# Column terms of layer 0's operand loaded as 32 rows, with the maxima's row written after them

### Which function is being tuned?

```python
attn = jnp.einsum('bqd,bkd->bqk', q * SCALE, k)
rel_h = jnp.einsum('bhwc,hkc->bhwk', r_q, Rh)
rel_w = jnp.einsum('bhwc,wkc->bhwk', r_q, Rw)
attn = attn.reshape(b * NH, h, w, h, w) + rel_h[:, :, :, :, None] + rel_w[:, :, :, None, :]
attn = jax.nn.softmax(attn.reshape(b * NH, hw, hw), axis=-1)
out = jnp.einsum('bqk,bkd->bqd', attn, v)
```

### Which lines change?

The two transfers of column terms (`W_HI` and `W_LO`) of each half of `qs` move 32 rows instead of 31. The thirty-second row of `W_HI` lands on row 31, where the maxima go, so ScalarE now waits for all 17 loads of a pair before it issues the maxima's two transfers, for every pair of layer 0; before, it waited once per image for the spill of the terms. The thirty-second row of `W_LO` lands on row 63. The one-time loads of the constant key rows are cut in two pieces of 16 and 15 rows.

```diff
         w_hots = hots[HS:2 * HS - 1, :]
-        loads += [(il[a:a + WS - 1, :], w_hots) for a in (W_HI, W_LO)]
+        loads += [(il[a + i:a + j, :], w_hots[i:j]) for a in (W_HI, W_LO) for i, j in ((0, 16), (16, WS - 1))]
...
                 for c in range(2):
-                    sp.dma_start(qs_raw[W_HI:W_HI + WS - 1, slot, c], scr_rel[R_W_HI:R_W_HI + WS - 1, heads]).then_inc(done, 16)
-                    sp.dma_start(qs_raw[W_LO:W_LO + WS - 1, slot, c], scr_rel[R_W_LO:R_W_LO + WS - 1, heads]).then_inc(done, 16)
+                    sp.dma_start(qs_raw[W_HI:W_HI + WS, slot, c], scr_rel[R_W_HI:R_W_HI + WS, heads]).then_inc(done, 16)
+                    sp.dma_start(qs_raw[W_LO:W_LO + WS, slot, c], scr_rel[R_W_LO:R_W_LO + WS, heads]).then_inc(done, 16)
...
-                if layer == 0 and p == 0:
-                    act.wait_ge(spill_rel, upto("spill_rel", it, ms, 0))
+                if layer == 0:
+                    act.wait_ge(pair_in[p % 2], upto(("pair_a_in", "pair_b_in")[p % 2], it, "attn0", PAIR_LOADS * (p // 2 + 1)))
```

### What does the profiler show before the change?

How to read it: one execution, slowest core, us unless ns; L and a number is a source line. 1 busy time by engine, 2 the same in 40 slices (tenths; PEclk the granted TensorE clock), 3 DMA queues, 4 the chain that set the end, 5 groups by cost and what they waited for, 6 DMA issues and landing times.

```text
span 2507.6 us, 25019 instructions
## 1 busy us (share of the span) xinstructions
PE 1803.3 (72%) x8928; PEld 721.0 (29%) x8928; DVE 1223.2 (49%) x2526; ACT 1072.7 (43%) x1375; POOL 294.8 (12%) x191
## 2 busy tenths in 40 slices
PE   1445566678757887579876787679875797776868
PEld 0012222233312432124322343224321243223324
DVE  5533365425644466335654266444663456552542
ACT  1123533445334643347333463346433473345443
POOL 4002000401004010120004010030101200010000
PEclk7577768889879998789888898789987899888988
DMA  6212451163222551243511642225512434210300
GB/s 135 86 54 70 78 143 55 48 117 83 81 60 61 85 132 50 53 96 68 123 54 48 114 107 61 55 62 84 130 46 57 81 82 120 55 52 25 63 14 7
DMA packets 72149, 187.77 MB, mean 75 GB/s; under 512 B 21689, under 2 KB 23354, under 8 KB 65465
## 3 DMA queue, kind: packets, MB, share of 16 engines
q1 hardware_dynamic: 68184, 179.39, 31.2%
q10 hardware_dynamic: 3840, 6.79, 1.3%
HBM read 114.83 MB, written 58.20 MB: 69 GB/s over the span
## 4 chain that ended last, share of the span: by engine, by line
SPq 32%; PE 29%; DMA 13%; DVE 10%; issue 9%; ACT 5%; ACTq 1%; POOL 0%; DVEq 0%
SPq L483 9%; SPq L485 8%; PE psT L832 5%; PE psT L687 4%; PE psS L658 4%; DMA qs<-negr 4%; DMA qs<-scr_rel 4%; SPq L488 4%; PE psS L846 4%; PE psOM L709 3%; DMA lb<-ot 3%; SPq L449 3%; SPq L450 3%; SPq L491 3%; DVE mrow L1503 2%
## 5 line engine op out<-in xcount | busy, mean ns | idle before, releaser
L1087 ACT ACTIVATE probs<-psT 128x1024 f32<-128x1024 f32 (+7 forms) x768 | 623.1, 836 | 859.7 <-PE psT L687 513.2
L1401 DVE TENSOR_REDUCE mx<-psS 128x1 f32<-128x512 f32 (+3 forms) x1152 | 688.9, 641 | 614.2 <-PE psS L658 513.9
L687 PE MATMUL psT<-qs,ks 128*128 128x512 f32 x768 | 379.8, 576 | 363.6 <-issue 172.1
L658 PE MATMUL psS<-ka,qa 128*128 128x512 bf16 x768 | 332.3, 443 | 40.2 <-DVE mx L1401 23.3
L687 PEld LDWEIGHTS psT<-qs,ks 128*128 128x128 f32 x768 | 160.9, 224 | 450.0 <-issue 276.4
L690 PE MATMUL psT<-qr,kr 97*128 97x512 bf16 (+3 forms) x576 | 205.3, 385 | 66.4 <-DMA qr<-negb 65.5
L709 PE MATMUL psOM<-probs,v 128*32 128x512 f32 x1536 | 233.7, 632 | 11.8 <-ACT probs L1087 11.8
L832 PE MATMUL psT<-xf,w1s 97*128 97x512 f32 x384 | 185.6, 617 | 2.1 <-DVE mrow L1503 1.8
L846 PE MATMUL psS<-probs,w2s 128*96 128x512 f32 x384 | 180.7, 596 | 0.8 <-ACT att L1146 0.8
L1530 DVE TENSOR_TENSOR qs<-psOM,qs 32x768 fp32r<-32x768 f32 x128 | 121.8, 952 | 119.0 <-ACT qs L1121 117.1
L658 PEld LDWEIGHTS psS<-ka,qa 128*128 128x128 bf16 x768 | 77.1, 104 | 356.3 <-DVE mx L1401 277.2
(11 more groups left out here) (162 smaller groups left out, 1766.9 us busy)
## 6 DMA issues: line engine op xcount, KB each, us to landing
scr_rel<-qs SPq DMA_DIRECT2D x16, 1536.0 KB, 12.7
qs<-scr_rel SPq DMA_DIRECT2D x96, 248.0 KB
qs<-scr SPq DMA_DIRECT2D x144, 128.0 KB
scr<-split SPq DMA_DIRECT2D x24, 576.0 KB, 4.7
qr<-scr SPq DMA_DIRECT2D x48, 192.0 KB, 7.7
scr<-kr SPq DMA_DIRECT2D x24, 384.0 KB, 8.7
ks<-scr SPq DMA_DIRECT2D x72, 128.0 KB
qa<-scr SPq DMA_DIRECT2D x32, 192.0 KB, 5.5
```

What stands on the lines that cost most here:

```text
L658: last = mm(bank[:, 0:n], q[0:rows, h, t * P:(t + 1) * P], k[0:rows, h, kc * HALF:kc * HALF + n], start=True, stop=not diagonal)
L687: last = mm(o[:, a:b], ks[:, p % 2, hh, keys], qs[:, p % 2, kt // 2 % 2, hh, a:b], start=True, stop=True)
L1087: A(probs[:, n % 4, q0:T], psT[:, t_slot(ts, m), q0:T], ACT.Exp).then_inc(t_free, 1)
L1401: V.reduce_max(mx[layer][:, p % 2, (h % 2) * NT + t, kc:kc + 1], psS[:, s_bank(st, fill), 0:max_cols(layer, t, kc)], AX).then_inc(s_free, 1)
```

### How fast was the old version?

| | before |
|---|---|
| median of 3 runs | 2505.99 us (2505.09 to 2507.34) |
| the profiled execution | 2509.41 us, span 2507.6 us |
| granted TensorE clock, mean | 0.854 |
| TensorE (PE) busy | 1803.3 us, 72% |
| VectorE (DVE) busy | 1223.2 us, 49% |
| ScalarE (ACT) busy | 1072.7 us, 43% |
| SyncE's queue (q1) | 179.39 MB, 31.2% of 16 DMA engines |
| chain that ended last | SPq 32%, PE 29%, DMA 13%, DVE 10%, issue 9%, ACT 5% |

### What was expected?

Layer 0's TensorE was taken to be bound by transfers; about 245 us from three waits plus some 35 us from smaller ones gave 2506 - 280 = about 2226 us, predicted as 2225 us, range 2165 to 2310 us.

### What happened to the run time?

New time over old: 0.8483, so faster.

| | before | after |
|---|---|---|
| median of 4 runs | 2506.66 us | 2127.72 us (2125.24 to 2130.47) |
| span of the profiled execution | 2507.6 us | 2127.6 us |
| granted TensorE clock, mean | 0.854 | 0.915 |
| PE busy | 1803.3 us | 1741.9 us |

The ratio is 0.8483, with a 95% interval of 0.8459 to 0.8506. The direction was as forecast.

The account below looks back on a forecast made before the run.

Parts of the forecast that it names:

- 31 rows are not spread over the DMA engines as 32 would be: SyncE's 31-row transfers in layer 0: read as poorly spread, about 25 GB/s against 121 GB/s for a 128-row transfer.
- A pair's load shrinks from over 50 us to about 20: Loads of a pair in layer 0: at the 128-row transfer's rate 256 KB take about 2 us, shortening the whole load.
- The late start of a pair whose loads are not in ("issue"): TensorE's start of a layer 0 pair with late loads: 172.1 us, 130 back; first image's 34.5 us keeps part.
- ScalarE's wait for the gathers: Gathers stuck behind loads on SyncE's queue: ScalarE stands 114.1 us, TensorE with it 93.4 us; 70 us expected back.
- The maxima's row: Maxima's row in flight together with layer 0's loads: 74.0 us of waiting, 45 expected back, a short transfer remaining.
- Some 35 us more from smaller waits and from matmuls that run slowly after a long idle: Beyond the three large waits: some 35 us back from smaller waits on late rows and slow matmuls after long idles.
- ScalarE's new wait should find the loads landed: ScalarE's added wait for a pair's loads before sending the maxima: loads should already be in; no size given.
- The three large waits: Late pair starts, standing for stuck gathers, and the maxima's row: together about 245 us expected back.

### Why the prediction had the cause right and the size wrong

**The main cause of the outcome.** Each 31-row transfer of column terms ran on a single DMA engine; with 32 rows each runs on sixteen. Before, a stretch in which one of them drained shows 6.3% of sixteen engines in use, at about 26 GB/s, and the same share stands in the trace from 519 to 526 us, where TensorE stood before a third pair; after, the stretch of a load shows all sixteen in use at 161 GB/s. With 31 rows put back in the changed kernel it took 2532.84 us, slower than before; with each 31-row transfer cut into 30 rows and one, and nothing else changed, the kernel before fell to 2113.97 us. So neither the 32nd row nor the new order of the maxima nor the cut of the constant key rows brings the gain; the spreading does. With it TensorE's idle time before the scores of layer 0 fell by 319.6 us and its busy time by 61.4 us, which is the whole gain. The forecast took back too little of the waits, and of the slow matmuls behind them: that is the step that failed.

**"31 rows are not spread over the DMA engines as 32 would be": right.** It was read from one issue of 10.20 us for 248 KB beside a 128-row transfer that moved 121 GB/s. The Trainium skill (DMA: Bandwidth & Descriptors, "Why a DMA increments its semaphore by 16 and not by 1") gives the rule behind it: the transfer takes the largest number of engines, up to 16, that divides the slowest dimension (longer than 1) of both its source and its destination, so that a prime number of rows above 16 leaves one. The traces agree: 31 rows used one engine, and 30 rows, which that rule puts on 15, gave the full gain. The count of packets under 512 B on the page of the profile shows the same, first for the kernel before, then with each 31-row transfer cut into 30 rows and one:

```profile
DMA packets 72149, 187.77 MB, mean 75 GB/s; under 512 B 21689, under 2 KB 23354, under 8 KB 65465
```

```profile
DMA packets 73589, 187.79 MB, mean 89 GB/s; under 512 B 23128, under 2 KB 24793, under 8 KB 66904
```

The second has 1439 small packets more. There are 96 such transfers. If each engine that takes part leaves one small packet, 16 packets (15 and one) where there was one make 96 x 15 = 1440; the count shows the sum of 16, not how it is split. That each engine that takes part writes its own completion is also what that section of the Trainium skill says.

**"A pair's load shrinks from over 50 us to about 20": right.** A third pair's load took 56.7 us before (first issue at 470.35 us, the pair's start at 527.02 us). After, the issues of the same load end after about 7 us and the sixteen engines are full for some 20 us; the pair starts without idle at 418.21 us, 40 us after the first issue, when TensorE is done with the pair before.

**The late start of a pair whose loads are not in ("issue"), 172.1 us, 130 expected back: the step that failed most.** The wait vanished from TensorE's list altogether, 42 us more than forecast. The prediction held back these 42 us for the first image, to which it gave 34.5 us. That was a misreading. The first image had two such waits in the kernel before, here for 80 to 200 us of the span (us in total, times, longest us):

```profile
PE psT L687 <- issue: 56.7, 2, 34.5
```

Of these 56.7 us only 12.6 are left, now put down to the maxima's row. For the 7.6 us that were held back beyond the 34.5 no row was named. In the timeline of TensorE a third pair before started like this, and after like the second line:

```profile
527.02 2.04 PE L687 MATMUL psT<-qs,ks 128*128 128x512 f32 x4 [14.20 <-issue]
```

```profile
418.21 1.20 PE L687 MATMUL psT<-qs,ks 128*128 128x512 f32 x4
```

**ScalarE's wait for the gathers, 70 us expected back: 80 measured.** ScalarE's own wait fell from 114.1 to 11.1 us, and TensorE's behind it from 93.4 to 13.3 us. The chain was right: the gathers of layer 1's output were stuck on SyncE's queue behind the loads of layer 0's first two pairs, and in the trace before, those of one image go out at 425.50 us, as the last of these loads has been issued.

**The maxima's row, 45 us expected back: 58 measured**, from 74.0 to 16.0 us, and 12.6 of these 16.0 are the first image's. The other images together wait 3.4 us for the row; the prediction had left 29 us for a short flight.

**"Some 35 us more from smaller waits and from matmuls that run slowly after a long idle": too little.** The smaller wait of these scores, for later quarters of the rows, gave 9.9 us. It came to 12.4 us after, and before to this (us in total, times, longest us):

```profile
PE psT L687 <- DMA qs<-scr_rel: 22.3, 14, 5.0
```

PE's busy time gave 61.4 us at an equal number of matmuls, so this term measured 71 us, 36 more than forecast. The same group of four matmuls in the lines above took 2.04 us after an idle of 14.20 us and 1.20 us without one. Windows of the kernel before, right behind three idles of one image of 12.2, 4.8 and 14.2 us (us, PE busy, PEld, DVE, ACT, POOL, then the granted clock, DMA share, GB/s), show why:

```profile
457.80:461.60 3.80, 3.78 (x9) 1.50 (x9) 2.08 (x3) 2.15 (x3) 3.72 (x2) 0.50 0.01 2
478.80:482.80 4.00, 4.00 (x10) 1.84 (x11) 2.46 (x4) 1.85 (x2) 0.00 (x0) 0.57 0.06 27
527.00:531.50 4.50, 4.21 (x12) 2.27 (x16) 0.00 (x0) 3.25 (x4) 0.00 (x0) 0.50 0.14 37
```

In these stretches the granted clock is 0.50 to 0.57, at or near its lower level, 1.2 instead of 2.4 GHz. Had the matmuls run at the full clock there, the busy times of 3.78, 4.00 and 4.21 us would have been an estimated 6 us shorter per image, or 46 us in eight; these rows would have given that ahead of time. The mean clock rose from 0.854 to 0.915 once the idles were gone.

**"ScalarE's new wait should find the loads landed": right.** In the third pair shown above, ScalarE sends the maxima 0.03 us after they are computed, and in the first image 0.5 us after. The 12.6 us that TensorE still stands in the first image are the flight of the maxima while the engines are full with the second pair's loads: with the old order, in the kernel with 30 rows and one, the same wait was 11.4 us. With 31 rows the new wait does hold ScalarE up, and that kernel took 0.8% longer than before. The kernel without the new wait, with 30 rows and one, came out at 0.842 of before where the change is at 0.8483, so order and extra row together may cost some 0.6%; which of them it is stays open.

**Why the range did not hold.** The failed step is the size of the terms, every one of which was put too low; the mechanism held:

| us taken back | forecast | measured |
|---|---|---|
| late start of a pair | 130 | 172 |
| TensorE behind ScalarE's wait for the gathers | 70 | 80 |
| maxima's row | 45 | 58 |
| smaller waits and slow matmuls | 35 | 71 |
| together | 280 | 381 |

The three large waits sum to 339.5 us, and all of them had one cause. The prediction took back 245 us of them, or 72%, and 310 us came back. Taking back all four waits before these scores, 362 us, but for the 34.5 us, and the estimated 46 us of slow matmuls, would have given about 2133 us; the misses that were left in such a sum, some 8 and 15 us, happen to offset each other in part.

### What carries over to other kernels?

Look at a transfer's number of rows, not only its bytes: when a queue stands for 10 us over a quarter of a megabyte, read the DMA share of that stretch, and 6% of sixteen engines means one engine. Pad the rows to a number with a large divisor up to 16, or cut off a single row; here both work, and which cut is best has to be timed, since cutting 31 rows into 16 and 15 lost some 60 us of the gain. When one cause explains all the waits of a line, count the whole sum of them, and add the clock that the idles had taken from the matmuls behind them.

### What did the runs show of the hardware that was not expected?

Nearly the same bytes on SyncE's queue kept the engines busy for different times by how they were cut: as a mean of the sixteen about 782 us in the kernel before, 902 us with 30 rows and one, 943 with 32 rows, and 1023 with 16 and 15.

With loads spread, a load fills all sixteen engines, and a small transfer that is sent in the midst of it takes longer. ScalarE's transfers of maxima took 1.9 us in the median to land where they had taken 4.8 us before, but the longest took 11.2 us where it had been 8.6. Before, then after:

```profile
DMA to landing us min/median/max: 1.7/4.8/8.6
```

```profile
DMA to landing us min/median/max: 1.7/1.9/11.2
```

So TensorE's wait for layer 1's maxima did not shrink (65.5 us before, 63.8 after), and its longest grew from 6.4 to 9.8 us. One such wait of 8.33 us ended at 302.79 us; from 288 to 303 us SyncE's transfers alone had 97 to 102% of the sixteen engines.
